# GNN layer: writes of q parts moved six chunks behind the K/V rows, q values kept in the accumulator's space

## What was changed

The q values of all chunks stay in the space of the accumulator, whose first 4,800 columns are not needed before the edge loop; each chunk's columns are cleared once its low part is made. The q parts of chunk c are made and written six to seven iterations later, through three buffers in place of two. The x groups are flipped from iteration four on (before: two) and projected one iteration after. The first test of the edges' order moves from chunk one to three, the second test with the greatest offset from chunk five to nine, and GpSimd, not VectorE, makes the number of passes and starts to gather without the sign that the windows are ready. The third x load and the rest of the source indices move too.

```diff
@@ -33,6 +33,9 @@
+X_LAG = 4
+Q_LAG = 6
+Q_BUFS = 3
@@ -100,8 +103,7 @@
-        q_rest = sb("q_rest", [P, 2, CHUNK, DIM])
-        q_parts = sb("q_parts", [P, 2, CHUNK, Q_PARTS, DIM], bf16)
+        q_parts = sb("q_parts", [P, Q_BUFS, CHUNK, Q_PARTS, DIM], bf16)
@@ -119,7 +121,9 @@
-        acc = sb("acc", [MSG, NODES_PAD])
+        acc_all = sb("acc", [P, NODES_PAD])
+        acc = acc_all[0:MSG, :]
+        q_rest = acc_all[:, 0:NODE_TILES * DIM].rearrange("p (t d) -> p t d", d=DIM)
@@ -251,6 +255,9 @@
+        def rows_of(c, first=0, last=CHUNK):
+            return slice(CHUNK * c + first, CHUNK * c + last)
@@ -269,30 +276,30 @@
-                             q_parts[:, c % 2, :, :, :].rearrange("p t k d -> p t (k d)")
-                             ).then_inc(q_written[c % 2], 16)
+                             q_parts[:, c % Q_BUFS, :, :, :].rearrange("p t k d -> p t (k d)")
+                             ).then_inc(q_written[c % Q_BUFS], 16)
 
             sp.dma_start(src_sb[:, 0:X_TILES], src[:, 0:X_TILES]).then_inc(src_head_ready, 16)
             sp.dma_start(w_all[0:DIM, :], weights[0:DIM, :]).then_inc(weights_ready, 16)
             sp.dma_start(w_all[DIM:DIM + 1, :], weights[DIM:DIM + 1, :]).then_inc(weights_ready, 16)
             load_x(0)
             load_x(1)
+            load_x(2)
             sp.dma_start(dst_sb[:, :], dst).then_inc(edges_ready, 16)
             sp.dma_start(first_sb[:, :], first_dst.to_broadcast([P, GROUPS])).then_inc(first_ready, 16)
-            load_x(2)
-            for c in range(CHUNKS):
+            for c in range(CHUNKS + Q_LAG + 1):
                 if c + X_BUFS < CHUNKS:
                     load_x(c + X_BUFS)
-                write_kv(c)
-                if c == 1:
+                if c < CHUNKS:
+                    write_kv(c)
+                if c == 3:
                     sp.dma_start(src_sb[:, X_TILES:], src[:, X_TILES:]).then_inc(src_ready, 16)
-                if c >= 1:
-                    write_q(c - 1)
-            write_q(CHUNKS - 1)
+                if c > Q_LAG:
+                    write_q(c - Q_LAG - 1)
 
             passes = number_of_passes(sp)
-            for h in range(2):
-                sp.wait_ge(q_written[h], 16 * (CHUNKS // 2))
+            for h in range(Q_BUFS):
+                sp.wait_ge(q_written[h], 16 * len(range(h, CHUNKS, Q_BUFS)))
@@ -368,16 +375,16 @@
-                if g == 3:
+                if g == 4:
                     pool.wait_ge(low_ready, 1)
                     nc.gpsimd.partition_all_reduce(low[:, 1:2], low[:, 0:1], P, bass.bass_isa.ReduceOp.max
                                                    ).then_inc(low_all_ready, 1)
-                if g == 5:
-                    pool.wait_ge(low_all_ready, 1)
-                    pool.wait_ge(high_ready, 1)
-                    nc.gpsimd.partition_all_reduce(high[:, 1:2], high[:, 0:1], P, bass.bass_isa.ReduceOp.max
-                                                   ).then_inc(high_all_ready, 1)
+            pool.wait_ge(low_all_ready, 1)
+            pool.wait_ge(high_ready, 1)
+            nc.gpsimd.partition_all_reduce(high[:, 1:2], high[:, 0:1], P, bass.bass_isa.ReduceOp.max
+                                           ).then_inc(high_all_ready, 1)
             pool.wait_ge(high_all_ready, 1)
+            nc.gpsimd.tensor_copy(high_i[:, :], high[:, 1:2]).then_inc(passes_ready, 1)
@@ -386,8 +393,6 @@
-                pool.wait_ge(windows_ready, 2 * p + 1)
@@ -447,56 +452,57 @@
-                nc.vector.tensor_copy(q_rest[:, h, PART_A:CHUNK, :], banks[:, PART_A:CHUNK, 2 * DIM:3 * DIM]
+                nc.vector.tensor_copy(q_rest[:, rows_of(c, PART_A), :], banks[:, PART_A:CHUNK, 2 * DIM:3 * DIM]
                                       ).then_inc(b_staged, 1)
 
             def rest_part(c):
-                h = c % 2
                 dve.wait_ge(q_high_ready, c + 1)
-                nc.vector.tensor_tensor(q_rest[:, h, :, :], q_rest[:, h, :, :], q_parts[:, h, :, 0, :], ALU.subtract
-                                        ).then_inc(q_rest_ready, 1)
+                nc.vector.tensor_tensor(q_rest[:, rows_of(c), :], q_rest[:, rows_of(c), :],
+                                        q_parts[:, c % Q_BUFS, :, 0, :], ALU.subtract).then_inc(q_rest_ready, 1)
 
             def low_part(c):
-                h = c % 2
                 dve.wait_ge(q_middle_ready, c + 1)
-                nc.vector.tensor_tensor(q_parts[:, h, :, 2, :], q_rest[:, h, :, :], q_parts[:, h, :, 1, :],
-                                        ALU.subtract).then_inc(q_low_ready, 1)
-
-            quarter = NODES_PAD // 4
-            for c in range(CHUNKS):
-                stage_b(c)
+                nc.vector.tensor_tensor(q_parts[:, c % Q_BUFS, :, 2, :], q_rest[:, rows_of(c), :],
+                                        q_parts[:, c % Q_BUFS, :, 1, :], ALU.subtract).then_inc(q_low_ready, 1)
+
+            def clear(c):
+                dve.wait_ge(q_low_ready, c + 1)
+                return nc.vector.memset(q_rest[:, rows_of(c), :], 0.0)
+
+            for c in range(CHUNKS + Q_LAG + 1):
+                if c < CHUNKS:
+                    stage_b(c)
                 if c == 0:
-                    nc.vector.memset(acc[:, 0:quarter], 0.0)
-                if c == 1:
+                    nc.vector.memset(acc_all[:, NODE_TILES * DIM:NODES_PAD], 0.0)
+                if c == 3:
                     dve.wait_ge(edges_ready, 16)
                     dve.wait_ge(first_ready, 16)
                     link(nc.vector.tensor_tensor(rel_g, dst_g, first_sb[:, :].unsqueeze(2)
                                                  .to_broadcast([P, GROUPS, GROUP_TILES]), ALU.subtract))
-                rest_part(c)
-                if c == 1:
                     nc.vector.tensor_reduce(low[:, 0:1], rel[:, :], AX.X, ALU.min, negate=True).then_inc(low_ready, 1)
-                if 2 <= c < 5:
-                    nc.vector.memset(acc[:, quarter * (c - 1):quarter * c], 0.0)
-                if c == 5:
+                if 4 <= c < 4 + SLOTS:
+                    nc.vector.memset(q_diag[c - 4][:, :, :, :], 0.0)
+                if c == 9:
                     dve.wait_ge(low_all_ready, 1)
                     link(nc.vector.tensor_scalar(sorted_flag[:, :], low[:, 1:2], 0.0, None, ALU.is_le))
                     link(nc.vector.tensor_scalar(base_f[:, :], first_sb[:, :], sorted_flag[:, 0:1], None, ALU.mult))
                     link(nc.vector.tensor_tensor(rel_g, dst_g, base_f[:, :].unsqueeze(2)
                                                  .to_broadcast([P, GROUPS, GROUP_TILES]), ALU.subtract))
-                low_part(c)
-                if c == 5:
                     nc.vector.tensor_reduce(high[:, 0:1], rel[:, :], AX.X, ALU.max).then_inc(high_ready, 1)
+                if Q_LAG <= c < CHUNKS + Q_LAG:
+                    rest_part(c - Q_LAG)
+                if c > Q_LAG:
+                    low_part(c - Q_LAG - 1)
+                if c > Q_LAG + 1:
+                    clear(c - Q_LAG - 2)
+                if c == CHUNKS:
                     link(nc.vector.tensor_copy(start_f[0:1, :], base_f[0:1, :]))
                     link(nc.vector.tensor_copy(start_i[0:1, :], start_f[0:1, :]))
-                if c >= CHUNKS - SLOTS:
-                    nc.vector.memset(q_diag[c - (CHUNKS - SLOTS)][:, :, :, :], 0.0)
-                if c == 8:
-                    dve.wait_ge(high_all_ready, 1)
-                    nc.vector.tensor_copy(high_i[:, :], high[:, 1:2]).then_inc(passes_ready, 1)
-                    dve.wait_ge(passes_ready, 1)
-                    dve.sem_inc(windows_ready, 1)
+            link(clear(CHUNKS - 1))
             dve.wait_ge(ids_made, 4)
             nc.vector.tensor_copy(identity_bf[:, :], identity[:, :]).then_inc(constants_ready, 1)
+            dve.wait_ge(constants_ready, 1)
+            dve.sem_inc(windows_ready, 1)
@@ -634,22 +640,21 @@
-                    act.wait_ge(q_low_ready, c - 1)
                 nc.scalar.copy(kv_stage[:, h, 0:PART_A, :], banks[:, 0:PART_A, 0:2 * DIM])
-                nc.scalar.copy(q_rest[:, h, 0:PART_A, :], banks[:, 0:PART_A, 2 * DIM:3 * DIM]).then_inc(a_staged, 1)
+                nc.scalar.copy(q_rest[:, rows_of(c, 0, PART_A), :], banks[:, 0:PART_A, 2 * DIM:3 * DIM]
+                               ).then_inc(a_staged, 1)
 
             def high_part(c):
-                h = c % 2
                 act.wait_ge(a_staged, c + 1)
                 act.wait_ge(b_staged, c + 1)
-                if c >= 2:
-                    act.wait_ge(q_written[h], 16 * (c // 2))
-                nc.scalar.copy(q_parts[:, h, :, 0, :], q_rest[:, h, :, :]).then_inc(q_high_ready, 1)
+                if c >= Q_BUFS:
+                    act.wait_ge(q_written[c % Q_BUFS], 16 * (c // Q_BUFS))
+                nc.scalar.copy(q_parts[:, c % Q_BUFS, :, 0, :], q_rest[:, rows_of(c), :]).then_inc(q_high_ready, 1)
 
             def middle_part(c):
-                h = c % 2
```

(45 more changed lines are left out.)

## The program it belongs to

```python
q = (x @ Wq + bq).reshape(6250, 8, 12)
k = (x @ Wk + bk).reshape(6250, 8, 12)
v = (x @ Wv + bv).reshape(6250, 8, 12)
e = (edge_attr @ We + be).reshape(-1, 8, 12)          # 206250 edges, sorted by dst
score = exp(clip((k[src] * q[dst] / sqrt(12) * e).sum(-1, keepdims=True), -5, 5))
wv = segment_sum(v[src] * score, dst, 6250)
z = segment_sum(score, dst, 6250)
out = layernorm(x + (wv / (z + 1e-6)).reshape(6250, 96))
```

## The kernel as it stood

| | before |
|---|---|
| median of 3 runs | 2105.34 us (2103.51 to 2106.97) |
| the profiled execution's own time | 2102.13 us |
| its span in the profile | 2100.1 us |
| TensorE matmul busy | 1807.6 us (86%) |
| VectorE busy | 1242.1 us (59%) |
| ScalarE busy | 292.0 us (14%) |
| GpSimd busy | 1552.9 us (74%) |
| mean granted TensorE clock | 0.512 of full speed |

### One profiled run, no edit

One profiled execution on the slowest core, in us unless ns is written; L12 is line 12 of the kernel. 1 busy time (PEld: TensorE's weight loads), 2 busy tenths in 40 slices (PEclk: granted clock), 3 DMA queues, 4 the chain that ended last, 5 costly groups with the idle time before them and its releaser, 6 DMA issues.

```text
span 2100.1 us, 40575 instructions
## 1 busy us (share of the span) xinstructions
PE 1807.6 (86%) x8306; PEld 1596.1 (76%) x8306; DVE 1242.1 (59%) x3444; ACT 292.0 (14%) x1331; POOL 1552.9 (74%) x1632
## 2 busy tenths in 40 slices
PE   6899988888888888888888888888888888888883
PEld 5799977777777777777777777777777777777772
DVE  6566655555555555555555555555555555555556
ACT  4211111111111111111111111111111111111104
POOL 6677777777777777777777777777777777777772
PEclk8555555555555555555555555555555555555555
DMA  6555544444544444444444444444444444444542
GB/s 226 172 144 139 142 134 132 132 134 131 134 130 134 131 134 131 135 131 134 132 134 132 133 132 133 132 133 132 131 134 131 134 131 135 131 134 130 135 130 86
DMA packets 207175, 284.26 MB, mean 135 GB/s; under 512 B 59301, under 2 KB 138890, under 8 KB 207146
## 3 DMA queue, kind: packets, MB, share of 16 engines
q0 software_dynamic: 76864, 157.00, 28.7%
q1 hardware_dynamic: 130282, 126.94, 20.7%
HBM read 272.70 MB, written 11.00 MB: 135 GB/s over the span
## 4 chain that ended last, share of the span: by engine, by line
POOL 59%; issue 21%; DMA 6%; DVE 6%; PE 5%; POOLq 1%; DVEq 1%; ACT 1%; SPq 0%; ACTq 0%
POOL kv L395 59%; DMA kv<-kv_table,idx 5%; PE banks L790 2%; PE banks L818 1%; DVE prod L541 1%; DVE msg L528 1%; PE banks L808 1%; DVE score L562 1%; DVEq L553 1%; DMA q_table<-q_parts 1%; PE banks L740 1%; DVE hot_bf L512 1%; POOLq L393 0%; POOLq L404 0%; ACT y L721 0%
## 5 line engine op out<-in xcount | busy, mean ns | idle before, releaser
L395 POOL DMA_INDIRECT kv<-kv_table,idx x1580 | 1504.3, 952 | 490.8 <-issue 404.6
L790 PE MATMUL banks<-w_all,edge 97*128 97x96 f32 x3224 | 804.4, 431 | 233.8 <-DVE prod L547 230.3
L790 PEld LDWEIGHTS banks<-w_all,edge 97*128 97x128 f32 x3224 | 719.7, 328 | 273.4 <-issue 247.3
L818 PEld LDWEIGHTS banks<-hot,msg 128*104 128x104 f32 x3224 | 657.8, 294 | 84.1 <-issue 74.8
L818 PE MATMUL banks<-hot,msg 128*104 128x32 f32 x3224 | 594.5, 349 | 6.8 <-DVE msg L528 6.8
L541 DVE TENSOR_TENSOR prod<-kv,banks 128x384 f32<-128x384 f32 x395 | 218.7, 554 | 573.4 <-DMA kv<-kv_table,idx 573.4
L808 PE MATMUL banks<-q_diag,hot_t 128*128 128x384 bf16 x1209 | 469.0, 526 | 0.9
L698 ACT ACTIVATE msg<-clipped 128x32 f32<-128x32 f32 x403 | 92.4, 229 | 1371.4 <-DVE clipped L569 1369.4
L547 DVE TENSOR_TENSOR prod<-prod,banks 128x384 f32<-128x384 f32 x403 | 223.1, 554 | 13.9
L562 DVE TENSOR_REDUCE score<-prod 128x32 f32<-128x384 f32 x403 | 219.9, 546 | 0.1
L808 PEld LDWEIGHTS banks<-q_diag,hot_t 128*128 128x128 bf16 x1209 | 161.2, 149 | 77.0 <-issue 73.5
(11 more groups left out here) (61 smaller groups left out, 237.6 us busy)
## 6 DMA issues: line engine op xcount, KB each, us to landing
edge<-in_edge_tiles SPq DMA_DIRECT2D x403, 192.0 KB, 2.6
q_diag<-q_table SPq DMA_DIRECT2D x1612, 18.0 KB
kv<-kv_table,idx POOLq DMA_INDIRECT x1580
kv_table<-kv_stage SPq DMA_DIRECT2D x10, 480.0 KB, 3.0
q_table<-q_parts SPq DMA_DIRECT2D x10, 360.0 KB, 3.6
x_buf<-in_x_tiles SPq DMA_DIRECT2D x10, 240.0 KB, 3.4
x_res<-in_x_rows SPq DMA_DIRECT2D x10, 210.0 KB
out_nodes<-y SPq DMA_DIRECT2D x10, 210.0 KB
```

The source lines that it names most:

```text
L395: nc.gpsimd.indirect_dma_start(out=kv[s][:, j, :], out_offset=None, in_=kv_table, in_offset=bass.IndirectOffsetOnAxis(ap=idx[s][:, j:j + 1 ...
L790: last = nc.tensor.matmul(e_ps[b1][:, j * DIM:(j + 1) * DIM], edge[s1][:, j * TILE:(j + 1) * TILE], w_edge, start=True, stop=True)
L818: last = nc.tensor.matmul(sum_ps[b1], msg[b1][:, j, :], hot[slot(u, -1)][:, j, :], start=(j == 0), stop=(j == GROUP_TILES - 1))
```

## Forecast, written ahead of the run

GpSimd's K/V gather stream was taken to bound the kernel: its start 9 us earlier, over half of that lost to one wait for group 8's message, gave 2101.5 us, range 2095 to 2109.

## Measured

About level: a run takes 0.28% less time than it did.

The changed kernel takes 2099.97 us (median of 10 runs, 2097.25 to 2101.99), against 2106.47 us for the kernel before (median of 10, 2103.51 to 2106.99). The ratio is 0.9972, with a 95% interval of 0.9962 to 0.9982: about 6 us less. The profiled executions have spans of 2100.1 us before and 2095.1 us after. The ratios leave out one execution, of the kernel in experiment five, which took 4473.7 us at a mean granted clock of 0.20.

A forecast was written before the change was run, and what follows sets the result against it.

The forecast's parts named there:

- the start of GpSimd's stream sets the end: K/V gathers: the end goes by when GpSimd starts and whether it is ever held; one gather every 1.25 us.
- The first gather at about 56 us: GpSimd's first K/V gather: at about 56 us, 9 us earlier, behind the greatest offset.
- chunk nine staged near 50 us: VectorE's staging of K/V rows: chunk nine near 50 us, against 60.89 before.
- the greatest offset's computation: Behind chunk nine: 1.85 and 1.74 us and small steps, then GpSimd's reduction, put the first gather at about 56.
- GpSimd would then be held for group 8's message until about 123 us: 49th gather: made about 4 us earlier than its old 126.92 us, after one wait for group 8's message.
- the loop's start: Edge loop's first product: at about 86 us, 11 to 12 later, about 4 us less than the slack of 15.7.
- the end of the last low part of q: Work behind chunk nine: x projection, copies and about 8 us of q parts end near 76 us, against 64.4 before.
- the predicted hold: Wait for group 8's message ahead of the 49th gather: takes over half of the 9 us gained.
- five steps of 3 us and four of 5: Staging of K/V chunks: estimated 3 us for each early chunk and 5 for the later ones.
- the gap between messages: Edge loop: messages came 4.15 us apart when TensorE alone set the pace.
- The other way: TensorE's clock falls sooner, chunk nine staged at 56 us, loop starts near 94, kernel takes 2110 us; no separate chance given.

The follow-up runs named there:

- experiment five: The changed kernel with the x groups flipped again from iteration two and projected from three on, q parts still six late: 2113.59 us, ratio 1.0002 to the kernel before.

## Review

### Why the time fell, and where the prediction was right or wrong

The main cause: GpSimd issues 1580 K/V gathers back to back, and the kernel ends a fixed stretch behind the last. The change lets the first begin at 56.35 us and not at 65.48, 9.13 us earlier, because the K/V table is written before GpSimd has finished its own x gathers. About 3 of the 9 us are given back in longer gathers and 1 in the last stage, which leaves 5 in the traced spans and about 6 in the medians (2106.47 to 2099.97 us, ratio 0.9972). With GpSimd's start alone put back behind the q parts, the first gather came at 70.75 us and the kernel took 0.29% more than the one before.

Point by point:

- **That the start of GpSimd's stream sets the end: right.** Moving it back by 14.4 us cost 12 us; holding GpSimd 10 us at one later gather cost 8.
- **The first gather at about 56 us: right in size (56.35), wrong in its reason.** The prediction had chunk nine staged near 50 us and the greatest offset's computation behind it as the last wait. Chunk nine was staged at 43.19. The greatest offset was ready at 48.3. What came last was GpSimd itself: its x gathers ran until 53.86, with 6.33 us idle in front of its first reduction, then 1.89 us ahead of the first K/V gather.
- **That GpSimd would then be held for group 8's message until about 123 us: wrong, the step that failed.** The 49th gather began at 119.17 us with nothing but the usual 0.30 us ahead of it; the message had ended at 111.39. The term that was mis-sized is the loop's start. Chunk nine was staged at 43.19 us and not near 50. From there to the end of the last low part of q it took 26.1 us, as the prediction had it, so that end came at 69.3 us and not near 76, and the loop's products came 6.5 us later than before and not 11 to 12 (the row of 74.37 us is the second group's products, not the first's, and moved to 80.84). These 5 us are the whole of the predicted hold. The prediction's own steps did not end near 50 either: from the 10.72 us at which VectorE began to stage chunk zero in the kernel before, five steps of 3 us and four of 5 end at 45.7. Besides, the gap between messages was taken as 4.15 us throughout, while in the traced execution the first groups came 3.1 us apart at a granted clock of 0.95 (85 to 96 us). By their mean clock most executions had no such spell of full clock, and it was not needed: in the trace of the changed kernel with the exponentials in PSUM the groups came 4.15 us apart, group 8's message ended at 116.53 us, and the 49th gather began at 118.44 unheld. But the margin is then small. With the loop moved 0.5 us back by ten small copies, and the groups 4.15 us apart, the 49th gather waited 1.3 us; with 29 copies, which moved it by 9.4 us, 10.4 us.
- **That the gathers behind that are as long as before: assumed, and wrong by 3 us.** A K/V gather takes 0.945 us, but if it begins 0.04 us or more behind the start of a VectorE instruction with two inputs in SBUF, it ends later by as much as that instruction still runs less 0.12 us: 1.26 us for one that begins 0.11 us into the 0.55 us message multiply. While TensorE sets the pace, three gathers with their holds fit one group of 4.15 us, so that the two meet again and again. GpSimd starts earlier, while group 8's message ends no earlier (111.39 us against 111.26), so that stretch lasts until 281 us and not 252. Besides, the first gathers now run beside the late q parts, whose subtractions have two inputs in SBUF; the excess there, up to 70 us, is 1.6 us against 0.1 before, about half of what is given back. In all 28 of the first 200 gathers were over 1.1 us in place of 18. With the multiply's second input read from PSUM the gathers beside it went back to 0.95 us, those beside the q parts did not (five over 1.1 us are left), and the changed kernel took 2087.86 us, 0.8% less than the kernel before.
- **Why the sum came out close all the same.** The predicted hold of about 5 us did not occur, and 3 to 4 us that the prediction had left out did. Two errors of opposite sign made 2101.5 of what was 2100, so that the sum came this close is in part luck.
- **The other way, by which TensorE's clock falls sooner and puts chunk nine at 56 us and the kernel at 2110: did not happen.** The granted clock was 1.00 up to 48 us, when chunk nine had been staged; the kernel before had spells of 0.50 at 26 to 30 and at 50 to 54 us.

Which parts of the change are needed: GpSimd's start without the windows' sign alone gave nothing (0.9997). That and the later x groups without touching the q parts gave 0.9993, first gather 63.81 us. All but the later x groups gave 1.0002, first gather 60.01 us: TensorE then waited 5.13 us for x gathers ahead of chunk eight. All, but with the q parts one chunk behind in place of six, gave 0.9971, the same as the change, first gather 57.60 us. So it takes the three together, and six chunks of lag buy nothing over one with three buffers. Which of the lag by one, the third buffer, the order of the loads and the later tests on VectorE is needed was not tried apart.

The Trainium skill, "SBUF — State Buffer", section "Who interferes with whom", states that a VectorE instruction with two SBUF inputs contends with a GpSimd instruction that reads SBUF, and that one with at most one SBUF input, outside the 2-port performance modes, does not. The traces agree: beside the message multiply with both inputs in SBUF gathers took up to 1.34 us, beside the product of K rows with PSUM and beside VectorE's reduction 0.95. The same section infers that such a two-input instruction leaves GpSimd's building of descriptors alone, since it takes only the read interface. For these gathers, whose indices lie in SBUF, the measurement differs and decides: one that began at 44.67 us beside the 1.84 us subtraction of offsets took 2.58 us.

### What to carry to other kernels

Where one engine's stream is the limit, ask of any change ahead of it only when its first instruction can start, and list all that must be done by then, the engine's own earlier work included: once the table was early, only that counted. An in-order queue should meet work that waits for another engine behind the work that others wait for. And look at the length of the limiting instruction itself, not only at the gaps: two inputs in SBUF on VectorE cost GpSimd's gathers some 11 us here, nearly twice what the change of schedule brought.

### What the runs showed of the hardware that was not expected

- An indirect gather on GpSimd is held by a VectorE instruction with two SBUF inputs that started before it, until that one ends: 1.26 us in place of 0.95 beside a 0.55 us multiply, 2.58 us beside a 1.84 us subtraction. Products with one input in PSUM and reductions did not hold it. Two inputs in SBUF are not the only case: in the kernel before a gather beside the 0.43 us multiply of the group bases by a flag held per partition took 1.10 us, and one beside a clearing of the accumulator with a two-input subtraction right behind it 1.98, held, by the same measure, until that subtraction ended; one beside the clearing alone took 0.94 in the changed kernel. Timelines of VectorE and GpSimd of the changed kernel, first the subtraction, then a reduction:

```profile
44.59 1.84 DVE L489 TENSOR_TENSOR rel<-dst_sb,base_f 128x1612 f32<-128x1612 int32 x1
...
44.67 2.58 POOL L374 DMA_INDIRECT x_kv<-in_x_nodes,src_sb  x1 [0.30 <-issue]
...
141.92 0.54 DVE L568 TENSOR_REDUCE score<-prod 128x32 f32<-128x384 f32 x1
...
141.99 0.95 POOL L400 DMA_INDIRECT kv<-kv_table,idx  x1 [0.31 <-issue]
```

- Which of the two pays turns on some hundredths of a microsecond. Among the first 200 gathers of the changed kernel every one that began up to 0.03 us behind the message multiply took 0.94 or 0.95 us, and the multiply 0.59 to 0.62 in place of 0.55. From 0.04 us on it was the gather that paid, 1.33 us at first and less the later it began, and the multiply took 0.55.

```profile
135.72 0.61 DVE L534 TENSOR_TENSOR msg<-kv,msg 128x384 f32<-128x384 f32 x1
...
135.75 0.94 POOL L400 DMA_INDIRECT kv<-kv_table,idx  x1 [0.30 <-issue]
...
114.99 0.55 DVE L534 TENSOR_TENSOR msg<-kv,msg 128x384 f32<-128x384 f32 x1
...
115.03 1.33 POOL L400 DMA_INDIRECT kv<-kv_table,idx  x1 [0.30 <-issue]
```

- TensorE's granted clock is not the same from one execution of a kernel to the next. In the trace of the changed kernel it was the full one up to 48 us and again from 86 to 99 us, after 16 us in which TensorE did next to nothing, and 0.515 in the mean. The trace with ten small copies on ScalarE ahead of the loop, which moved the loop by 0.5 us, had the same idle stretch, no second spell and 0.512, and the message of group 8 came 7 us later. With 29 copies five executions of one kernel had 0.515 or 0.516 and five 0.512 or 0.513, and their medians lie 5 us apart. So a margin read from one trace need not be that of the other executions.
- The same kernel took 2104.6 and 2105.0 us on two chips and 2113.8 on a third, so only ratios on one chip were compared.
